# Attention and a routed layer on one core: second keys prepared ahead of the first step, residual loaded sooner, one rounding a slot later, one joint inversion of sums a step

## What was changed

- The second keys (`kb`): their product, copy to `key_raw_sb` and swap come in the preparations, before the second down projection, and not in slot 2 of step 0; their rotation comes in slot 1 (before: 5), high part in slot 2 (6), low part in slot 4 (7).
- The rope and the low part of pair 0's second queries go from GpSimd to VectorE (`first_rope(1, h)`, `first_rest(1, h)`).
- The residual's load is issued ahead of the inverses' transfers of step 0, and not behind them.
- `round_query(g, 1, 1)` of later steps comes in slot 2, behind `latent_weights`, and not in slot 1.
- Sums: one inversion a step, in slot 8, takes the second half of pair g-1 and the first half of pair g together (16 columns); before, there were two of 8 columns, in slots 5 and 11. The write to DRAM is one in place of two, and both reads stand behind it.

```diff
 def column(u):
-    return 4 * (u % 2) + block_of(u) % 4
+    return 8 * (u // T) + 4 * (u % 2) + block_of(u) % 4
...
 RING = (4, 5, 6)
 ATT_BANK = 7
-PRE = {"cq0_0": 0, "cq0_1": 1, "m": 4, "ka": 5, "a_0": 6, "b_0": 7, "mask": 4, "cq1_0": 3, "cq1_1": 1}
+PRE = {"cq0_0": 0, "cq0_1": 1, "m": 4, "ka": 5, "a_0": 6, "b_0": 7, "mask": 4, "kb": 5, "cq1_0": 3, "cq1_1": 1}
 LAST_OUT = (0, 1, 2, 3, 7, 4, 0, 1)
...
     nxt, old = g + 1 < PAIRS, g >= 1
     if g == 0:
-        names += {0: ["A_1"], 1: ["B_1"], 2: ["kb"], 3: ["v_0", "v_1"]}.get(u, [])
+        names += {0: ["A_1"], 1: ["B_1"], 3: ["v_0", "v_1"]}.get(u, [])
     names += ["m"] * (u == 2 and nxt) + ["n"] * (u == 3 and old)
...
         causal16 = sb("causal16", [P, P], BF16)
         low_col = sb("low_col", [P, UNITS])
-        sum_col = sb("sum_col", [P, 2, 8])
-        inv_col = sb("inv_col", [P, 2, 32])
-        inv_row = sb("inv_row", [32, 2, P])
+        sum_col = sb("sum_col", [P, 2, 16])
+        inv_col = sb("inv_col", [P, 32])
+        inv_row = sb("inv_row", [32, P])
         rank_sb = sb("rank_sb", [P, T, NE])
...
                     sp.dma_start(far_home(batch, a, b), far_group(batch, a, b)).then_inc(far_moved[batch], 16)
-            def write_inverse(n, c):
-                sp.wait_ge(inv_ready, 2 * n + c + 1)
-                sp.dma_start(inv_dram[c, :, :].rearrange("h (i p) -> (h i) p", p=P), inv_row[0:8, c, :]
-                             ).then_inc(inv_written, 16)
+            def write_inverse(g):
+                sp.wait_ge(inv_ready, g + 1)
+                sp.dma_start(inv_dram.rearrange("c h (i p) -> (c h i) p", p=P), inv_row[0:16, :]).then_inc(inv_written, 16)
             def read_inverse(n, c):
-                sp.wait_ge(inv_written, UNF * (2 * n + c + 1))
+                sp.wait_ge(inv_written, UNF * (n + c + 1))
                 if n >= 1:
...
             turn_query(0, 0, 1)
             place_keys(0)
+            turn_key(1)
             sp.dma_start(ow_sb[:, :], ow[0, :, :]).then_inc(ld_ow, 16)
...
                     turn_query(0, 1, 0)
                     turn_query(0, 1, 1)
-                    turn_key(1)
                     place_keys(1)
...
                         turn_query(g + 1, 0, 1)
                     move_far(g - 1, 1, 8, 12)
-                    write_inverse(g - 1, 1)
-                    read_inverse(g - 1, 1)
                 if g + 2 < PAIRS:
...
                     turn_query(1, 0, 0)
                     turn_query(1, 0, 1)
-                write_inverse(g, 0)
-                read_inverse(g, 0)
-                if g == 0:
                     sp.wait_ge(job_done, done_at(0, "v_1"))
                     sp.dma_start(y[:, :, :], xres.rearrange("(i p) d -> p i d", p=P)).then_inc(ld_y, 16)
+                write_inverse(g)
+                if g >= 1:
+                    read_inverse(g - 1, 1)
+                read_inverse(g, 0)
                 if g + 1 < PAIRS:
...
                     turn_query(g + 1, 1, 1)
                 move_far(g, 0)
-            write_inverse(PAIRS - 1, 1)
+            write_inverse(PAIRS)
             read_inverse(PAIRS - 1, 1)
...
                 if g == 0 and u < 2:
                     query(0, 1, u, 0)
-                if g == 0 and u == 2:
-                    key(1, 0)
                 if g == 0 and u == 3:
...
             def latent(c):
                 cq = [open_job(None, f"cq{c}_{part}") for part in range(2)]
-                if c == 1:
-                    pe.wait_ge(ld_x1, UNF)
                 for k in range(KD):
...
             o = open_job(None, "mask")
             pe.matmul(o[:, 0:P], causal16[:, :], id16[:, :], start=True, stop=True).then_inc(job_done, 1)
+            pe.wait_ge(ld_x1, UNF)
+            key(1, None)
             latent(1)
...
             def copy_key(c):
-                o = job(0 if c else None, f"k{'ab'[c]}")
+                o = job(None, f"k{'ab'[c]}")
                 act.activation(key_raw_sb[:, half(c)], o, ACT.Copy).then_inc(key_raw, 1)
...
                     act.wait_ge(job_done, turned_at(g - 1, u + 4))
                 if g >= 1 and u % 8 == 0:
-                    act.wait_ge(inverted, 2 * g - 1 + u // 8)
+                    act.wait_ge(inverted, g - 1 + u // 8)
                 act.wait_ge(masked, UNITS * g + u + 1)
...
                     o, scores = probs(u), score_ps(u)
                 act.activation(o, scores, ACT.Exp, scale=-1.0, bias=low_col[:, u:u + 1],
-                               accum_out=sum_col[:, u // 8, column(u):column(u) + 1]).then_inc(exped, 1)
+                               accum_out=sum_col[:, (g + u // 8) % 2, column(u):column(u) + 1]).then_inc(exped, 1)
...
                 if g == 0 and u == 1:
                     rotary_weights(1)
-                if g == 0 and u == 2:
-                    copy_key(1)
                 if g == 0 and u == 3:
                     copy_values(0)
                     copy_values(1)
-                if g == 0 and u == 5:
-                    round_query(0, 1, 0)
-                if g == 0 and u == 6:
-                    round_key(1)
-                    round_query(0, 1, 1)
-                if u in (0, 1) and old:
-                    round_query(g, 1, u)
+                if g == 0 and u in (4, 5):
+                    round_query(0, 1, u - 4)
+                if u == 0 and old:
+                    round_query(g, 1, 0)
                 if u == 2 and nxt:
                     latent_weights(g + 1, g)
+                if g == 0 and u == 2:
+                    round_key(1)
+                if u == 2 and old:
+                    round_query(g, 1, 1)
                 if u == 3 and old:
...
             copy_query(0, 0, 1, None)
             round_key(0)
+            copy_key(1)
             round_query(0, 0, 0)
...
                 if h == 1:
                     pool.wait_ge(rope_set, 3 * k)
-                elif k > 2:
+                else:
                     pool.wait_ge(q_lo_set, k)
...
             pool.memset(maskrow[:, 0:S - P], 0.0).then_inc(zero_set, 1)
-            pool.memset(inv_col[:, :, :], 1.0).then_inc(zero_set, 1)
+            pool.memset(inv_col[:, :], 1.0).then_inc(zero_set, 1)
             pool.memset(far_sb[0][:, 0:2, :, 7 * 32:], 0.0).then_inc(zero_set, 1)
             pool.memset(far_sb[1][:, 0:2, :, 5 * 32:], 0.0).then_inc(zero_set, 1)
-            pool.wait_ge(zero_set, 4)
+            pool.memset(sum_col[:, 0, T:], 1.0).then_inc(zero_set, 1)
+            pool.wait_ge(zero_set, 5)
             rotary_weights(0)
...
                 if g == 0:
                     rotary_weights(1)
-                    rope(0, 1, 0)
-                    rope(0, 1, 1)
-                rest_of_query(g, 1, 0)
-                rest_of_query(g, 1, 1)
                 if old:
+                    rest_of_query(g, 1, 0)
+                    rest_of_query(g, 1, 1)
                     rest_of_attended(g - 1, 0)
...
                                   ).then_inc(key_lo_set, 1)
-            def first_rope(h):
-                rows, cols = rot_rows(h), half(0)
-                dve.wait_ge(q_turned[0][h], 2 * UNF)
-                dve.tensor_tensor(swp[rows, 0, :], swp[rows, 0, :], cos_sin[rows, 1, cols], ALU.mult).then_inc(rope_set, 1)
-                dve.tensor_tensor(raw[rows, 0, h, :], raw[rows, 0, h, :], cos_sin[rows, 0, cols], ALU.mult
+            def first_rope(c, h):
+                rows, cols = rot_rows(h), half(c)
+                dve.wait_ge(q_turned[c][h], 2 * UNF)
+                dve.tensor_tensor(swp[rows, c, :], swp[rows, c, :], cos_sin[rows, 1, cols], ALU.mult).then_inc(rope_set, 1)
+                dve.tensor_tensor(raw[rows, c, h, :], raw[rows, c, h, :], cos_sin[rows, 0, cols], ALU.mult
                                   ).then_inc(rope_set, 1)
-                dve.wait_ge(rope_set, 3 * h + 2)
-                dve.tensor_tensor(raw[rows, 0, h, :], raw[rows, 0, h, :], swp[rows, 0, :], ALU.add).then_inc(rope_set, 1)
-            def first_rest(h):
-                dve.wait_ge(q_hi_set, h + 1)
-                dve.tensor_tensor(q_lo[:, h, half(0)], raw[:, 0, h, :], q_hi[:, h, half(0)].bitcast(F32), ALU.subtract
+                dve.wait_ge(rope_set, 6 * c + 3 * h + 2)
+                dve.tensor_tensor(raw[rows, c, h, :], raw[rows, c, h, :], swp[rows, c, :], ALU.add).then_inc(rope_set, 1)
+            def first_rest(c, h):
+                dve.wait_ge(q_hi_set, 2 * c + h + 1)
+                dve.tensor_tensor(q_lo[:, h, half(c)], raw[:, c, h, :], q_hi[:, h, half(c)].bitcast(F32), ALU.subtract
                                   ).then_inc(q_lo_set, 1)
...
                 dve.transpose(far_probs(u), far_probs(u)).then_inc(far_turned, 1)
-            def invert(n, c):
-                k = 2 * n + c
-                dve.wait_ge(exped, UNITS * n + 8 * c + 8)
-                dve.reciprocal(inv_col[:, c, 0:8], sum_col[:, c, :]).then_inc(inverted, 1)
-                dve.wait_ge(inverted, k + 1)
-                if n >= 1:
```

(36 more changed lines are left out.)

## What the kernel has to compute

```python
x = layernorm(x + attention(x))            # x: 1024 tokens x 512, 32 heads
x = layernorm(x + lora_layer(x))           # base product, 8 experts of rank 16, top 2

# attention (latent, causal)
c_q = x @ w_q_down                         # 1024 x 192
q_nope = (c_q @ w_q_up_nope)               # per head 128
q_rope = rope(c_q @ w_q_up_rope)           # per head 64
c_kv = x @ w_kv_down                       # 1024 x 64, shared by the heads
k_rope = rope(x @ w_k_rope)                # 1024 x 64, shared by the heads
q_lat = einsum('hsd,hdr->hsr', q_nope, wuk)
scores = (q_lat @ c_kv.T + q_rope @ k_rope.T) / sqrt(192)
probs = softmax(where(causal, scores, min))
out_lat = probs @ c_kv
out = einsum('hsr,hdr->hsd', out_lat, wuv) # then all heads side by side
attention = out @ w_out
```

## Baseline

| | before |
|---|---|
| median of 3 runs | 726.48 us (726.41 to 731.7) |
| profiled execution, time | 725.8 us |
| its span | 724.0 us |
| TensorE (PE) busy | 668.8 us, 92% |
| VectorE (DVE) busy | 526.9 us, 73% |
| ScalarE (ACT) busy | 451.8 us, 62% |
| GpSimd (POOL) busy | 445.7 us, 62% |
| PE busy in 47 to 56 us | 1.35 us of 9, granted clock 0.77 |
| PE busy in 70 to 90 us | 9.56 us of 20, granted clock 0.82 |
| PE busy in 290 to 330 us | 39.33 us of 40, granted clock 1.00 |

### Profiler output for the unedited kernel

How to read it: one execution, slowest core, us unless ns; L and a number is a source line. 1 busy time by engine, 2 the same in 40 slices (tenths; PEclk the granted TensorE clock), 3 DMA queues, 4 the chain that set the end, 5 groups by cost and what they waited for, 6 DMA issues and landing times.

```text
span 724.0 us, 11248 instructions
## 1 busy us (share of the span) xinstructions
PE 668.8 (92%) x3439; PEld 471.0 (65%) x3439; DVE 526.9 (73%) x1185; ACT 451.8 (62%) x960; POOL 445.7 (62%) x398
## 2 busy tenths in 40 slices
PE   7858499999999999999999999999999999997796
PEld 3446267767776766676767676767676677664675
DVE  1547368787878777787878787878787878867574
ACT  2345557677676767585848585857676776754524
POOL 1055575959485859585867677676858594603460
PEclk9998799999999999999999999999999999999999
DMA  8313933546363636364636454554645363652003
GB/s 307 103 40 82 246 114 97 143 118 142 117 143 117 161 107 162 107 151 124 151 116 144 129 140 137 127 151 104 164 104 149 102 145 90 166 174 55 1 1 116
DMA packets 76154, 91.37 MB, mean 126 GB/s; under 512 B 10816, under 2 KB 59328, under 8 KB 75840
## 3 DMA queue, kind: packets, MB, share of 16 engines
q1 hardware_dynamic: 76096, 90.66, 46.8%
HBM read 35.83 MB, written 2.23 MB: 53 GB/s over the span
## 4 chain that ended last, share of the span: by engine, by line
PE 55%; POOL 15%; DVE 7%; DMA 7%; ACT 6%; issue 6%; SPq 3%; ACTq 0%; POOLq 0%; DVEq 0%
PE bank_ps L589 12%; PE bank_ps L565 8%; PE bank_ps L569 6%; PE bank_ps L567 6%; POOL raw L1039 5%; POOL swp L1035 5%; DMA swp<-raw 5%; POOL raw L1036 5%; PE bank_ps L580 4%; PE bank_ps L598 2%; PE bank_ps L612 2%; ACT far_sb L881 1%; PE bank_ps L614 1%; PE bank_ps L613 1%; PE bank_ps L546 1%
## 5 line engine op out<-in xcount | busy, mean ns | idle before, releaser
L1164 DVE CUSTOM_DVE_ANT_0 bank_ps<-bank_ps,maskrow 128x128 f32<-128x128 f32 (+7 forms) x256 | 195.2, 763 | 129.6 <-PE bank_ps L569 128.6
L881 ACT ACTIVATE far_sb<-bank_ps,low_col 128x1024 f32<-128x1024 f32 (+3 forms) x128 | 122.2, 955 | 109.1 <-DVE low_col L1164 108.7
L565 PE MATMUL bank_ps<-key_hi,q_hi 128*128 128x512 f32 (+5 forms) x384 | 122.1, 372 | 22.8 <-ACT probs_sb L881 9.2
L589 PE MATMUL bank_ps<-turned,values 128*64 128x512 f32 (+3 forms) x768 | 141.1, 496 | 0.2 <-issue 0.2
L1046 POOL TENSOR_TENSOR q_lo<-raw,q_hi 128x512 fp32r<-128x512 f32 x62 | 79.0, 1284 | 81.7 <-ACT q_hi L836 80.3
L1184 DVE STREAM_TRANSPOSE far_sb<-far_sb 128x1024 f32<-128x1024 f32 (+3 forms) x124 | 127.9, 1041 | 0.5
L565 PEld LDWEIGHTS bank_ps<-key_hi,q_hi 128*128 128x128 f32 x384 | 68.4, 190 | 88.1 <-issue 47.8
L1035 POOL TENSOR_TENSOR swp<-swp,cos_sin 64x512 f32<-64x512 f32 x62 | 79.5, 1282 | 54.5 <-DMA swp<-raw 50.6
L567 PE MATMUL bank_ps<-key_lo,q_hi 128*128 128x512 f32 (+5 forms) x384 | 111.3, 344 | 0.0
L569 PE MATMUL bank_ps<-key_hi,q_lo 128*128 128x512 f32 (+5 forms) x384 | 111.2, 344 | 0.0
L589 PEld LDWEIGHTS bank_ps<-turned,values 128*64 128x64 f32 x768 | 48.4, 136 | 62.9 <-issue 56.1
(11 more groups left out here) (162 smaller groups left out, 1087.8 us busy)
## 6 DMA issues: line engine op xcount, KB each, us to landing
turned<-far_sb SPq DMA_DIRECT2D x192, 128.0 KB, 2.3
turned<-far_sb SPq DMA_DIRECT2D x180, 96.0 KB, 2.2
qw_sb<-in_qw SPq DMA_DIRECT2D x16, 576.0 KB, 4.8
ow_sb<-in_ow SPq DMA_DIRECT2D x16, 576.0 KB, 5.1
swp<-raw SPq DMA_DIRECT2D x128, 64.0 KB, 2.0
att<-inv_rows SPq DMA_DIRECT2D x64, 128.0 KB, 2.9
y<-in_x SPq DMA_DIRECT2D x1, 2048.0 KB, 10.1
out<-turned SPq DMA_DIRECT2D x8, 256.0 KB, 2.0
```

What stands on the lines that cost most here:

```text
L565: pe.matmul(o, q_hi[:, h, qs], key_hi[:, h, keys], start=True, stop=False)
L589: mm = pe.matmul(bank_ps[R * h:R * h + R, ATT_BANK, s:], values[:, j, :], src, start=(j == 0), stop=(j == 4 * c + 3))
L881: act.activation(o, scores, ACT.Exp, scale=-1.0, bias=low_col[:, u:u + 1], accum_out=sum_col[:, u // 8, column(u):column(u) + 1]).then_inc ...
L1164: dve.tensor_tensor_reduce(out=o, in0=o, in1=maskrow[:, S - width(u):], scale=-SCALE, scalar=BIG, op0=ALU.add, op1=ALU.min, accum_out=low_ ...
```

## Timing with the edit

Faster: a run takes 3.6% less time than it did.

The kernel after takes 702.07 us (median of 4 runs, 700.99 to 704.97); its time is 0.964 of the kernel before (95% interval 0.958 to 0.969), which in the same series took 728.9 us (median of 4 runs, 726.4 to 731.7). The profiled execution has a span of 700.7 us against 724.0, and TensorE's granted clock over the span is 0.995 against 0.984. TensorE's busy time fell from 668.8 to 663.8 us and VectorE's from 526.9 to 518.8.

A forecast was written before the change was run, and what follows sets the result against it. TensorE sets the pace, so the idle time taken from it counts. Second keys, turn, clock and steady steps: 726.5 - 6.3 - 8.4 - 1.5 - 6.0 = 704.3 us; predicted 704, 8 in 10 between 697 and 713.

The forecast's parts named there:

- The three waits that it named: TensorE's waits at slot 8 of step 0, the turn into step 1, and the steady steps: 6.3, 8.4 and 6.0 us gained.
- The second keys: Step 0: product before it, rotation three to four slots sooner; slot 8 near 49 us, 6.3 us gained.
- The eight operations that went to VectorE: Step 0, slots 3 to 6: second queries' rope and remainder, about 0.7 us each, 5.6 us of added VectorE work.
- The turn of step 0 into 1: Residual issued before slot 8: swap falls from 9.01 to 2 to 3 us, 8.4 us gained.
- 1.5 for the clock: Turn of step 0 into 1: about 1.5 us gained for TensorE's clock, granted at 0.82 there.
- The steady steps: In 12 steps TensorE waits 0.6 us for a bank; rounding one slot later frees it first, about 6 us gained.
- The joint inversion: Each step: frees 0.9 us of VectorE, not the limit; four slots, about 11 us, for some 6 us of transfers.
- The rival that the forecast named: Second half's inverse reaches slot 12 late, or VectorE stalls in slot 8: 742 us; slower by over 1% 0.02.

## Review

### Why the prediction was right

It said 704 us, 697 to 713, and the kernel takes 702.07. The three waits that it named are the three that the change removed. The main cause is that TensorE, the engine that sets the pace, stood idle for 18.3 us less: 7.6 us less up to slot 8 of step 0 (waits for the second keys), 8.0 at the turn into step 1 (waits behind a slow swap of queries), 3.2 in the 14 steps behind it (waits for a bank), and 0.5 us more at the end. The other 5.0 us of the 23.3 by which the span fell are busy time (668.8 to 663.8 us), as the clock granted over the span rose from 0.984 to 0.995.

The sum came out better than its terms. For waits the forecast had 6.3, 8.4 and 6.0 us, 20.7 in all, where 18.3 were measured; for the clock it had 1.5 us, where the busy time fell by 5.0. The two misses went opposite ways and nearly cancelled, which is luck. The forecast also counted from 726.5 us, where the median of four runs is 728.9: its gain was 22.2 us, the measured one is 26.8 by these medians and 23.3 by the spans. Point by point:

**The second keys (forecast 6.3 us, slot 8 near 49).** Slot 8 starts at 47.92 in place of 55.47 us, and with this part alone the kernel took 720.0 against 728.4 us, 8.4 less. TensorE's busy time up to slot 8 is the same in both (39.43 and 39.45 us), so all of the 7.55 us are idle time. A part of what the forecast left out may be the clock's. Before, TensorE stood idle for 2.3 us ahead of its first score, and the clock granted to it fell behind that:

```profile
29.00:31.00 2.00, 1.12 (x6) 0.92 (x7) 2.00 (x5) 0.00 (x0) 0.00 (x0) 1.00 0.49 200
31.00:33.00 2.00, 2.00 (x9) 1.72 (x8) 0.52 (x4) 1.08 (x4) 0.00 (x0) 0.60 0.00 0
33.00:35.00 2.00, 2.00 (x8) 1.61 (x7) 0.00 (x0) 0.61 (x3) 0.00 (x0) 0.54 0.27 66
35.00:37.00 2.00, 2.00 (x8) 1.04 (x8) 0.49 (x2) 1.43 (x6) 1.00 (x3) 1.00 0.16 39
```

These are windows of the kernel before: bounds and length, busy us of PE, PEld, DVE, ACT and POOL, then the granted clock, the DMA engines' share and GB/s. The clock is at 0.60 and 0.54 from 31 to 35 us, near the lower level of 1.2 GHz, half of full. The second keys' product comes behind this slow stretch, at 35.32 us, so the stretch makes it late. With the keys ahead of step 0 the product fills that wait, and the same windows show the full 2.4 GHz. The clock falls later, from 38.9 to 42.3 us:

```profile
31.00:33.00 2.00, 1.01 (x5) 0.86 (x5) 1.59 (x5) 0.82 (x3) 0.00 (x0) 1.00 0.37 150
33.00:35.00 2.00, 2.00 (x13) 1.75 (x12) 1.29 (x4) 1.42 (x6) 0.00 (x0) 1.00 0.00 0
35.00:37.00 2.00, 2.00 (x19) 1.77 (x18) 1.67 (x6) 1.71 (x8) 0.92 (x2) 1.00 0.40 96
...
39.00:41.00 2.00, 2.00 (x8) 1.61 (x7) 1.91 (x5) 0.39 (x1) 0.00 (x0) 0.50 0.05 12
```

There it costs nothing up to slot 8. From the start of the first keys' product to slot 8 it takes 33.8 us in each of the five kernels with the keys ahead, whether the clock fell in between or not. In the four kernels without them it takes 41.8 us with 3.4 us at half clock ahead of the wait at slot 8, 42.7 and 43.3 with 6.8, and 44.4 with 10.2. So 3.4 us more at half clock come with some 1 to 1.6 us there, and the slow stretch in the kernel before may account for most of what the forecast lacked; that is an estimate from these differences, and no run changed the clock alone.

The eight operations that went to VectorE cost little: from 41 to 44 us it is busy 2.97 of 3 us, and TensorE still waits 1.75 us at slot 8. The view puts this wait down to exponentials; in three kernels that are alike up to there, it puts one of 1.8 us down to the placing of the keys.

**The turn of step 0 into 1 (forecast 8.4 us and 1.5 for the clock).** The stretch from slot 8 to slot 3 of step 1 went from 33.51 to 23.36 us, 10.15 less: TensorE is idle for 3.91 us in place of 11.91 and busy for 19.45 in place of 21.60, with the clock granted from 70 to 90 us up from 0.82 to 1.00. The swap of 64 KB fell from 9.01 us to its usual 2. The 8.4 us were read from ScalarE's wait for the rope; TensorE's own wait was 8.1. The sizes came out, the book-keeping did not.

First, the sooner load alone shortens the stretch by 6.9 us, 6.5 of them idle time. Of the other 3.2 us the rounding has about 1: put back alone into slot 1, it brings back 1.0 us of idle time here, a wait of 1.2 us in front of the output weights' product. That run's stretch grew by 3.2 us, but 2.2 of them are busy time, with the clock at half from 47.7 to 54.5 us, in step 0, where no line of the edit acts. Second, the load's new place in the list is hardly needed in this kernel: with the load back behind the inverses' transfers the time was 704.3 us, and the stretch grew by 0.25 us. The joint inversion comes in slot 8 instead of 11 and takes the old place forward with it, so that the load is issued 7.4 us ahead of the swap and not 1.1. Either edit takes the residual out of the swap's way; the forecast gave the whole of it to the one. Third, the swap was put down to sharing with the 2 MB residual. That holds, but not in proportion to the bytes: with only 1 MB of it at the old place the swap still took 7.49 us, and nothing was gained (730.5 against 729.6 us). The far transfers issued behind the swap do not explain this, as with the sooner load the same twenty stand behind it and it takes 1.97 us. The Trainium skill, DMA: Bandwidth & Descriptors, section Issuing engines are not separate DMA queues, says that transfers end up on the same 16 engines and interleave there; the trace agrees, with a 64 KB swap at 9.01 us beside the residual and 1.97 us without it.

**The steady steps (forecast 6 us).** They became 5.7 us shorter, but only 3.15 us of that are idle time; this is the term that was sized too high. The waits named did go: thirteen of 0.6 us. In the steps TensorE got others at slot 9 in their place, 4.1 us together, ahead of the product that needs the far blocks. So part of the gain was handed to the next thing in line, which by the times is SyncE's list of transfers. The other 2.5 us are busy time. Of these some 1.9 are the end of the slow clock of the turn, which before reached 3.9 us into these steps (granted 0.51 from 88.98 to 92.90 us, and 1.00 in the kernel after); that is an estimate, half of the 3.9 us. Moving the rounding alone shortened the steps by 6.5 us, 4.8 of them idle time, and the kernel from 728.4 to 721.7 us. Putting it back alone took the kernel from 702.1 to 710.2 us. In the profiled executions that is 7.7 us: 3.7 in these steps (3.0 of them idle time), 3.2 in the turn (1.0 idle time) and 1.1 ahead of slot 8, with 0.3 less at the end. The 1.1 us is no effect of the edit, as there the first keys' product itself starts 1.1 us later (15.20 against 14.08 us). So by idle time the rounding is worth 4 to 5 us here. The step's reasoning held: ScalarE stood in slot 1 for GpSimd's rope, and the bank that TensorE needed in slot 3 was emptied behind it.

**The joint inversion (forecast nothing).** Putting the two inversions back left the time at 702.1 us. It saves 14.0 us of VectorE's time (518.8 us busy with it, 532.8 without), in an engine that does not set the pace. But the margin was misjudged: the transfers were put at 6 us, and in a middle step they took about 10:

```profile
197.57 0.43 SPq L434 DMA_DIRECT2D inv_rows<-inv_row  x1
...
202.64 2.46 SPq L441 DMA_DIRECT2D att<-inv_rows  x4
...
209.32 0.68 DVE L1203 TENSOR_TENSOR att<-att,bank_ps 128x512 f32<-128x512 f32 x1
```

SyncE waits for the write before it issues the reads, so the write of 8 KB issued at 197.57 took until about 202.6, 5 us, behind two weight loads of 576 KB issued at 196.51 and 197.09. The last of the four reads is issued near 204.5; with the 2.9 us that such a read takes to land in the median, it lands near 207.4, an estimate, 1.9 us ahead of its use. The rival that the forecast named (an inverse too late for slot 12) was closer than it looked.

What is left open: the three parts alone add up to 22.9 us (7.9, 8.4 and 6.6), where the kernel with all three and two inversions gained 26.3 in the same series. Some of the difference is the clock: with one part alone TensorE was busy for 668.7 to 670.9 us, no less than the 668.8 before, and with all three for 663.9. How the clock's slow stretches divide among the parts was not found. Moved alone the rounding saved 4.8 us of idle time in the steps, and put back it cost 3.0, because with the other parts in place the new waits at slot 9 are longer (4.1 us in the steps against 2.3); why they are was not found.

### What to carry to other kernels

Where one engine is busy nearly all the time, list its few waits and price the change by them; then look at the granted clock around them, as 5.0 of the 23.3 us here were the same work at a higher clock. A wait that is taken away can come back in front of the next thing in line: thirteen waits of 0.6 us went here, and 4.1 us of others came. An engine that works its list in order should round or copy late what nobody needs yet, if something behind it frees a bank. A large load wants to be issued well ahead of small urgent transfers, and how far ahead it is depends on every wait that stands before it in the same list: an edit elsewhere can move it just as well. Of a difference between two runs, take out first what lies where the edit does not act.

### What the runs showed of the hardware

The half clock behind the same 2.3 us wait varied from one execution to the next. Four kernels whose work up to slot 8 is alike reached it at 55.47, 57.22, 57.70 and 59.51 us, with a granted clock of 0.90, 0.80, 0.80 and 0.72 over 30 to 47 us. With the keys ahead of step 0 it was 47.9 to 49.0 us, at 0.90 to 1.00, and there the clock did not matter: the time from the first keys' product to slot 8 was 33.8 us in all five, and the spread of 1.1 us lies ahead of that product. The clock also fell without a long wait: in the kernel after it is at half from 38.9 us, and no idle stretch of TensorE from the second keys' product at 20 us up to there is longer than 1.25 us. The Trainium skill, TensorE: Matmul & The Clock Gate, section What's actually happening, says that the number of matmuls at half clock at a kernel's start differs between runs of one kernel; these traces agree, for slow stretches later than the start. The clock goes with the scatter of the kernel before, too: of its runs in the two series, those at a mean clock of 0.982 took 725.8 to 728.4 us, and the one at 0.973 took 734.1.

A transfer's landing time, as a row gives it, held only outside of bursts: the swap's 2.0 us became 9.01 beside the 2 MB residual. The inverse's write took 1.25 us in step 0 of the kernel before (issued at 67.00, the read behind it at 68.25), about 5 behind the two weight loads in the kernel after, and 6.0 in its step 0, where it is issued at 51.88 behind the residual's load at 49.07 and the read follows at 57.90.
